# Transposed feed-forward tiles, one per step, in a bank of the coming up tile

## The diff under test

Each row tile is now transposed in a step of its own, steps 3 to 6, after that step's up tile, into a bank that the next up tile will use. Its high half overwrites the rows in `y`; its low half goes through one buffer for all tiles, `low_tile`. The first down tile waits for the additions of the batch before, and the up tiles of steps 4 to 7 wait for a tile each. The room for `low_tile` comes from laying GpSimd's `nw_hi` over `idx`, so a piece of the 4-bit weights starts to load only when the piece before is stored. The loops over batches 1 and 2 are unrolled on GpSimd, ScalarE, VectorE and TensorE (SyncE's too).

```diff
-        nw_hi = sb("nw_hi", 209920, [P, WIDE], F32R)
+        nw_hi = sb("nw_hi", 204800, [P, WIDE], F32R)
+        low_tile = sb("low_tile", 209920, [P, T])
...
-        def tile(half, t):
-
-            return y[:, 2 * (t % 2) + half, :]
+        def tile_bank(t):
+            return ps[:, 4 + t % 2 * 2, :]
...
             def store_tiles(b):
                 for t in range(TT):
                     sp.wait_ge(tile_done, TT * b + t + 1)
-                    for half in range(2):
-                        sp.dma_start(xt_out[half][b, :, :, t * P:(t + 1) * P],
-                                     tile(half, t).rearrange("p (k t) -> p k t", k=KT)).then_inc(xt_stored[t % 2], 16)
+                    for src, dst, landed in ((y[:, t, :], xt_out[0], hi_stored), (low_tile[:, :], xt_out[1], lo_stored)):
+                        sp.dma_start(dst[b, :, :, t * P:(t + 1) * P],
+                                     src.rearrange("p (k t) -> p k t", k=KT)).then_inc(landed, 16)
...
+                at_least(pool, nf4_stored, 32 * c)
+                hold(pool, held)
                 pool.dma_start(idx[:, :], i_parts[c]).then_inc(piece_in, 16)
...
                 pool.wait_ge(piece_in, 48 * c + 48)
-                at_least(pool, nf4_stored, 32 * c)
...
-            def copy_tiles(b):
-                for t in range(TT):
-                    act.wait_ge(tr_done, TT * b + TT)
-                    if t < 2:
-                        act.wait_ge(x_stored, 16 * TT * (b + 1))
-                    at_least(act, xt_stored[t % 2], 64 * b + 32 * (t // 2))
-                    act.activation(tile(0, t).bitcast(F32R), ps[:, t, :], ACT.Copy).then_inc(tile_hi_done, 1)
+            def copy_tile(b, t):
+                act.wait_ge(tr_done, TT * b + t + 1)
+                if t == 0:
+                    act.wait_ge(x_stored, 16 * TT * (b + 1))
+                act.activation(y[:, t, :].bitcast(F32R), tile_bank(t), ACT.Copy).then_inc(tile_hi_done, 1)
...
                     silu(b, f)
+                    if 3 <= f < 3 + TT:
+                        copy_tile(b - 1, f - 3)
                     high_half(b, f)
-                    if f == 1:
-                        copy_tiles(b - 1)
...
-            def split_tiles(b):
-                for t in range(TT):
-                    dve.wait_ge(tile_hi_done, TT * b + t + 1)
-                    dve.tensor_tensor(tile(1, t), ps[:, t, :], tile(0, t), ALU.subtract).then_inc(tile_done, 1)
+            def split_tile(b, t):
+                dve.wait_ge(tile_hi_done, TT * b + t + 1)
+                at_least(dve, lo_stored, 16 * (TT * b + t))
+                dve.tensor_tensor(low_tile[:, :].bitcast(F32R), tile_bank(t), y[:, t, :], ALU.subtract).then_inc(tile_done, 1)
...
                     product(b, f)
+                    if 3 <= f < 3 + TT:
+                        split_tile(b - 1, f - 3)
                     low_half(b, f)
-                    if f == 1:
-                        split_tiles(b - 1)
...
-            def transposes(b):
-                for t in range(TT):
-                    pe.wait_ge(normed, TT * b + t + 1)
-                    for k in range(KT):
-                        last = pe.transpose(ps[:, t, k * P:(k + 1) * P], y[:, t, k * P:(k + 1) * P], ident[:, :])
-                    last.then_inc(tr_done, 1)
+            def transposes(b, t):
+                pe.wait_ge(normed, TT * b + t + 1)
+                for k in range(KT):
+                    last = pe.transpose(tile_bank(t)[:, k * P:(k + 1) * P], y[:, t, k * P:(k + 1) * P], ident[:, :])
+                last.then_inc(tr_done, 1)
...
-                transposes(b - 1)
                 for f in range(2, FT):
+                    if 4 <= f < 4 + TT:
+                        pe.wait_ge(tile_done, TT * (b - 1) + f - 3)
                     up(b, f)
                     if f == 2:
-                        at_least(pe, tile_done, TT * b)
+                        pe.wait_ge(o_read, TT * b)
+                    if 3 <= f < 3 + TT:
+                        pe.wait_ge(h_done, FT * b + f)
+                        transposes(b - 1, f - 3)
                     down(b, f - 2)
...
-            with pe.Fori(1, B - 1) as b:
+            for b in range(1, B - 1):
                 body(b)
```

More of the change, by code:

```diff
@@ L1371, in gated_ffn_phase @@
         tr_done, tile_hi_done, tile_done, x_stored = sem("tr_done"), sem("tile_hi_done"), sem("tile_done"), sem("x_stored")
-        xt_stored = [sem("xt_stored0"), sem("xt_stored1")]
+        hi_stored, lo_stored = sem("hi_stored"), sem("lo_stored")
         piece_in, nf4_step, nf4_stored = sem("piece_in"), sem("nf4_step"), sem("nf4_stored")
@@ L1397, in last_lo @@
             return m.pl[:, t % 2, 0:T]
-        def tile(half, t):
-            return y[:, 2 * (t % 2) + half, :]
+        def tile_bank(t):
+            return ps[:, 4 + t % 2 * 2, :]
         def every_b(eng, body):
             body(0)
-            with eng.Fori(1, B - 1) as b:
+            for b in range(1, B - 1):
                 body(b)
@@ L1461, in body @@
                     store_tiles(b - 1)
-                    sp.wait_ge(xt_stored[0], 64 * b)
+                    sp.wait_ge(hi_stored, 64 * b)
                     hold(sp, held)
-                    sp.wait_ge(xt_stored[1], 64 * b)
+                    sp.wait_ge(lo_stored, 64 * b)
                     hold(sp, held)
@@ L1541, in _ @@
             load(1)
-            with pool.Fori(1, B - 1) as b:
+            for b in range(1, B - 1):
                 for c in range(PIECES):
@@ L1628, in body @@
                     act.activation(small[:, 1, :], small[:, 0, :], ACT.Sqrt).then_inc(rooted, 1)
-            with act.Fori(1, B - 1) as b:
+            for b in range(1, B - 1):
                 body(b)
@@ L1753, in body @@
                     add_and_norm(b)
-            with dve.Fori(1, B - 1) as b:
+            for b in range(1, B - 1):
                 body(b)
```

## What the kernel has to compute

```python
x = L0_attn_x                                    # [4, 512, 512] float32
x = layernorm(x + attention(x, wq, wk, wv, wo))  # 32 heads, causal
# the gated feed-forward, 512 -> 1792 -> 512, weights base + mean|w - base| * sign(w - base)
gate, up = x @ W1.T, x @ W3.T
x = layernorm(x + (silu(gate) * up) @ W2.T)
x = layernorm(x + attention(x, wq1, wk1, wv1, wo1))
x = layernorm(x + x @ dequantize_nf4(w_idx, absmax).T + bias)
```

## Where the time went without the edit

| what | value |
|---|---|
| time, median of three | 1787.99 us |
| the profiled execution: its time / span | 1782.66 / 1781.1 us |
| TensorE matmuls, busy | 1560.1 us (88%) |
| VectorE / ScalarE / GpSimd, busy | 971.8 / 712.4 / 826.6 us |
| 773 to 866 us, inside batch 1: TensorE busy, granted clock | 92.76 of 93.00 us, 1.00 |
| 1002 to 1016 us, start of batch 3: TensorE busy, granted clock | 9.98 of 14.00 us, 0.92 |
| wait of GpSimd for TensorE ahead of the next batch's loads | 76.8 us in 2 waits |

### Its profile

One profiled execution on the slowest core, in us unless ns is written; L12 is line 12 of the kernel. 1 busy time (PEld: TensorE's weight loads), 2 busy tenths in 40 slices (PEclk: granted clock), 3 DMA queues, 4 the chain that ended last, 5 costly groups with the idle time before them and its releaser, 6 DMA issues. The chain is left out here.

```text
span 1781.1 us, 26397 instructions
## 1 busy us (share of the span) xinstructions
PE 1560.1 (88%) x9634; PEld 1054.8 (59%) x9634; DVE 971.8 (55%) x1776; ACT 712.4 (40%) x1047; POOL 826.6 (46%) x1051
## 2 busy tenths in 40 slices
PE   6679999899887789999999999588999999998655
PEld 4445555555554478778788788454555555564444
DVE  6556667567557467521411423666657757667216
ACT  3256646556544534211211212234644644644200
POOL 5236536537533757784481780611533523612132
PEclk9889999999999999999999999889999999999868
DMA  5455556565686372220210421354342462443185
GB/s 180 134 127 140 139 134 158 145 168 146 168 240 183 113 254 83 102 88 7 101 59 6 148 89 48 96 152 129 105 135 62 122 177 73 124 125 112 45 283 191
DMA packets 166010, 226.70 MB, mean 127 GB/s; under 512 B 16897, under 2 KB 126721, under 8 KB 161665
## 3 DMA queue, kind: packets, MB, share of 16 engines
q1 hardware_dynamic: 154336, 187.61, 37.6%
q0 software_dynamic: 5408, 31.46, 5.0%
q10 hardware_dynamic: 6144, 6.03, 1.1%
HBM read 155.06 MB, written 69.21 MB: 126 GB/s over the span
## 5 line engine op out<-in xcount | busy, mean ns | idle before, releaser
L760 ACT ACTIVATE m_a_pt<-banks 128x1280 f32<-128x1280 f32 x256 | 316.9, 1238 | 233.1 <-PE banks L1227 231.7
L903 DVE TENSOR_REDUCE m_a_fm<-banks 128x1 f32<-128x512 f32 (+1 forms) x512 | 279.5, 550 | 137.3 <-PE banks L1182 137.3
L1176 PE MATMUL banks<-m_a_ks,m_a_qs 96*128 96x512 bf16 (+3 forms) x1024 | 258.7, 310 | 41.5 <-DVE m_a_fm L903 26.9
L1221 PE MATMUL banks<-m_a_qs,m_a_ks 99*128 99x512 bf16 (+3 forms) x1024 | 233.3, 306 | 27.2 <-DMA m_a_qs<-m_a_mneg 13.4
L903 DVE TENSOR_REDUCE m_a_bm<-banks 128x4 f32<-128x512 f32 x256 | 175.7, 686 | 108.8 <-PE banks L1182 107.3
L1221 PEld LDWEIGHTS banks<-m_a_qs,m_a_ks 99*128 99x128 bf16 x1024 | 91.4, 99 | 200.8 <-issue 92.0
L1249 PE MATMUL banks<-m_a_pt,m_a_vaug 128*17 128x512 f32 (+3 forms) x2048 | 179.9, 447 | 9.2 <-ACT m_a_pt L760 7.8
L116 PE MATMUL banks<-m_x_hi,m_part 128*128 128x512 f32 x448 | 177.2, 395 | 7.3 <-DVE m_pl L1665 5.8
L117 PE MATMUL banks<-m_x_lo,m_part 128*128 128x512 f32 x448 | 175.7, 392 | 0.0
L118 PE MATMUL banks<-m_x_hi,m_part 128*128 128x512 f32 x448 | 175.6, 392 | 0.0
L1182 PE MATMUL banks<-m_a_masks,m_a_identb 128*128 128x128 bf16 (+1 forms) x768 | 174.6, 243 | 0.0
(11 more groups left out here) (220 smaller groups left out, 3184.4 us busy)
## 6 DMA issues: line engine op xcount, KB each, us to landing
m_a_qs<-q_planes SPq DMA_DIRECT2D x64, 192.0 KB
m_a_ks<-k_planes SPq DMA_DIRECT2D x64, 192.0 KB
x<-m_y SPq DMA_DIRECT2D x48, 256.0 KB, 2.6
m_a_wpiece<-in_w SPq DMA_DIRECT2D x84, 128.0 KB, 3.6
m_a_wpiece<-in_mean_w SPq DMA_DIRECT2D x84, 128.0 KB, 7.2
m_raw<-in_w SPq DMA_DIRECT2D x21, 512.0 KB, 7.1
m_raw<-in_mean_w SPq DMA_DIRECT2D x21, 512.0 KB, 8.6
q_planes<-m_pl SPq DMA_DIRECT2D x24, 384.0 KB, 2.7
```

The costliest lines, as they stand in the source:

```text
L760: act.activation(pt[:, G % PTR, :], ps[1][:, 0:SC], ACT.Exp, scale=float(D) ** -0.5).then_inc(exp_done, 1)
L903: dve.tensor_reduce(out, ps[0][:, c0:c0 + n * k].rearrange("p (a k) -> p a k", k=k), AX.X, ALU.max).then_inc(s_read, 1)
L1176: return pe.matmul(ps[0][:, S_AT[i]:S_AT[i] + P * (i + 1)], qs[0:ROWS, q % RING, c0 + i * P:c0 + (i + 1) * P], ks[0:ROWS, q % RING, c0:c0 ...
L1221: return pe.matmul(ps[1][:, ST_AT[j]:ST_AT[j] + T - P * j], ks[0:rows, q % RING, c0 + j * P:c0 + (j + 1) * P], qs[0:rows, q % RING, c0 + P ...
```

## On the chip

The edit cost 1.3% of the run time.

The changed kernel takes 1812.41 us (median of four, 1812.02 to 1812.46) against 1788.51 us before in the same comparison: ratio 1.0126, 95% interval 1.0106 to 1.0146. It is slower by about 24 us, where 15 us faster was forecast, and lies outside the forecast range of 1767 to 1781 us.

A forecast was written before the change was run, and what follows sets the result against it. The prediction took TensorE to bound batches 1 to 3, so its waits there counted: 1788.0 us less 16.2 for waits and slow matmuls, plus 1 for switches, gave 1772.8 us, predicted as 1773, range 1767 to 1781 us.

The forecast's parts named there:

- the tile's chain: Steps 3 to 6: transposes 0.5 us, copy 0.60, split 0.69, hand-over, about 2.1 us, covered by 2.7 us of down matmuls.
- The 11.3 us wait ahead of the first down tile: TensorE's wait for the last split of transposed tiles, over batches 1 to 3: all 11.3 us can go.
- the slow matmuls behind it: After each such pause TensorE's matmuls run slow, losing about 1.6 us each, some 4.9 us in all, which can go.
- the forecast sum of 16.2: Gain in batches 1 to 3: 11.3 us of waits plus 4.9 us of slow matmuls, 16.2 us.
- 1 us for the switches: Splitting the transposes costs TensorE nine more switches at 0.1 us each, about 1 us added.
- The other side, as named: Slower, chance 0.03: late low-buffer stores make nine splits hold TensorE about 1.6 us, plus 1.6 us of clock each.
- the store of the single low buffer: Must finish within a step of 8.2 us; lands in 2.9 us at the median, 10.1 us at the longest.
- The time named there, 1801 us: Kernel time if stores land as late as the longest: 29 us lost against 16 gained, about 1801 us.
- off the path: GpSimd's longer piece, like the unrolled loops, lies off the path; no time was added for it.

## Afterwards

### Why the prediction was wrong

**Main cause.** The kernel is slower because each tile's copy and split were put into the engines' instruction streams behind work that waits for the very down tile which was to hide them. In steps 3 to 6 of a batch (a step is an up tile and a down tile) ScalarE does silu and then the copy, VectorE the product and then the split; silu waits for this step's down tile, because its `gate` buffer shares memory with the low halves of h that the down tile reads. TensorE then waits for the split: 24.8 us in 12 pauses of about 2.07 us, and the steps behind them lose another 15.0 us. Against these 39.8 us stand 15.2 us that were gained as forecast; with 7.0 us more at the start of batch 1 (below) that is about the 32.2 us by which the feed-forward ends later in the profiled execution. With the tile put first on both engines, and nothing else changed, no such wait is left and the kernel took 1776.35 us instead of 1812.41, against 1787.82 us before (ratio 0.993). With the tile first on ScalarE alone the 24.8 us stayed, to the digit, and the kernel took 1806.89 us in its one run.

**The step that failed.** The prediction counted the tile's chain from the start of its transposes: 0.5 us for them, 0.60 for the copy, 0.69 for the split and some hand-over, 2.1 us in all, under 2.7 us of down matmuls, with 1 us to spare. The durations were right: with the tile first the split ended 1.95 us after the transposes started (776.74 against 774.79 us), and the up tile started 1.25 us after that. What was wrong is where the chain starts. In the changed kernel ScalarE took the copy up 3.96 us after the transposes (782.36 against 778.40 us), when the down tile had ended and the silu had gone ahead. The prediction looked at which values the copy needs and not at what stands before it in its engine's stream. The wait that mattered was in the code shown, in `silu`, outside the diff.

As to such streams, the Trainium skill, page "Perfetto Trace Analysis", section "Tensor Engine Instruction (MATMUL, LD_WEIGHTS)", says that ScalarE and VectorE are strictly first in, first out. The trace agrees: the tile's bank was full by about 779.0 us, and the copy started 0.50 us behind the silu's start, at 782.36 us.

**What was right.** The 11.3 us wait ahead of the first down tile went away, as forecast, with the slow matmuls behind it. From the second to the eighth of a batch's products of silu and up (one per step) lie six steps; over 6 x 8.16 us they took 21.15 us in the three batches before, and 5.95 us with the tile first: 15.2 us less, which is the forecast sum of 16.2 less 1 us for the switches. The sum held for a kernel that was not the one changed: with the tile first on both engines the median, 1776.35 us, lies in the forecast range of 1767 to 1781 us.

**The other side, as named.** The prediction's way to a slower kernel was the store of the single low buffer, at up to 10.1 us. Not so: in the changed kernel those stores land in 2.9 us at the median and 4.5 us at most, and no split waits for one. The time named there, 1801 us, is 11 us under the measured one, and what nearness there is, is luck: the mechanism did not happen.

**GpSimd's piece "off the path".** The change makes each piece of the 4-bit weights wait for the stores of the piece before, and the prediction put that off the path, at nothing. That is not wholly true at the start of batch 1. The wait for the stores cost GpSimd 7.25 us ahead of its second piece, and the x loads of batch 1, issued after that piece, came later: TensorE waited 5.7 us for them in the profiled execution, and 1.6 us before, and the start of the batch took 25.03 us instead of 18.00. The 76.8 us in which GpSimd waits for TensorE in the kernel before lie ahead of the loads of batches 2 and 3, and give nothing to those of batch 1. How much of the 24 us this is stays open. With this part undone alone the kernel took 1805.89 us, 6.5 us less; but with the part kept and the copy alone put first it took 1806.89 us, and there TensorE waited 1.7 us for the x loads. With the part undone and the tile first on both engines the kernel took 1764.31 us (ratio 0.9883, 95% interval 0.9833 to 0.9933).

### What to carry to other kernels

When work moves into another engine's loop, list what stands before it in that engine's stream and what each of those instructions waits for, buffers that share memory included: the moved work starts no sooner than all of them. Where it is to hide under a piece of TensorE's work, no instruction ahead of it may wait for the end of that piece, and one such wait on the last of the engines in the chain is enough to undo it: with the copy moved ahead and the split left behind, all of the 24.8 us stayed. The other half, the split moved and the copy left, was not run; in the changed kernel the copy ended at 782.95 us and the split started at 783.10, so little could have been won by it. Slack read from a total of waits holds for the batches in which the waits lie, and not for another.

### What the runs showed of the hardware

Seven of the twelve pauses of TensorE of about 2.07 us were followed by a slow stretch, though it had matmuls without a break before and after the pause, and five were not: the granted clock was 0.57 to 0.66 in the 4 to 5 us behind the seven, and 1.00 behind the five. In batch 1 of the changed kernel (behind the first pause, after that, and behind the third pause; us, busy times, then the granted clock, DMA share and GB/s):

```profile
784.00:787.20 3.20, 3.20 (x9) 2.49 (x10) 0.57 (x1) 0.00 (x0) 2.36 (x4) 0.54 0.58 165
788.00:791.00 3.00, 3.00 (x14) 2.40 (x14) 0.00 (x0) 0.00 (x0) 0.76 (x2) 1.00 0.25 87
809.11:812.11 3.00, 3.00 (x13) 2.51 (x14) 0.77 (x1) 0.01 (x1) 2.75 (x4) 1.00 0.62 174
```

The granted clock in the first row is about half, the 1.2 GHz level, and matmuls start every 0.43 us; then it is full, 2.4 GHz, and they start every 0.23 us. The Trainium skill, page "TensorE: Matmul & The Clock Gate", section "Wait — 56ns, not 53.3ns?", gives 426.7 ns from start to start at 1.2 GHz for this width (512 columns), and the trace agrees. At 2.4 GHz the same section of the Trainium skill gives 215.7 ns; this kernel's trace shows about 227 ns, and that is the figure to use here.

The third row stands behind a pause of the same 2.07 us: the granted clock stayed full. Beyond the pause itself, the steps behind the seven pauses came out about 1.9 us longer than the same steps with the tile first, and those behind the five about 0.3 us. Over all twelve the steps are 39.85 us longer, and less 24.8 us of waits that leaves 15.0 us, or 1.25 us a pause. Why equal pauses lowered the clock in one case and not in the other, no run here shows; the DMA share, 0.58 and 0.62, was much the same.
